# Attention's weights prepared beside the wavelet, and the last quarter of rows re-laid inside attention

### What is the reference?

```python
for _ in range(3):
    cur, h, v, d = _dwt2(cur)
    details.append((h, v, d))
...
rec = _idwt2(rec, h * w[:, 0, None, None], v * w[:, 1, None, None], d * w[:, 2, None, None])
...
query = unit_projection(jnp.einsum('bsd,ed->bse', x, Wq) + bq)
keys = unit_projection(jnp.einsum('bsd,ed->bse', x, Wk) + bk)
values = unit_projection(jnp.einsum('bsd,ed->bse', x, Wv) + bv)
x_k = bind(keys, values)
s = jnp.cumsum(x_k, axis=1)
out = unbind(s, query)
...
h = _L0_tok_ref(x, ...)
h = h + _L0_attn_ref(_layernorm(h, axis=-1), ...)
```

### What was edited?

The weights' loads, their products with the Fourier matrix and the copies out of PSUM move into the wavelet stage (`AttentionPreparation`): SyncE loads them behind the wavelet's constants, TensorE multiplies in two PSUM banks, ScalarE instead of VectorE copies the products. The preparation block is gone. The wavelet stage re-lays three quarters and makes the statistics of two; attention's block re-lays the last quarter, and VectorE makes the statistics of blocks 4 to 7 there, ahead of its first sum of squares. `rstd` and `offset` are made in two halves, the second one inside attention's first two blocks. The kept weights lie in tensors that outlive the wavelet stage (`AttentionWeights`).

```diff
-    def block(self, dve, rows, mv, i):
-        base = self.PER * i + 1
+    def block(self, dve, rows, mv, i, turn=None):
+        base = self.PER * (i if turn is None else turn) + 1
         dve.wait_ge(self.done, base)
         dve.memset(self.tick[:, 0:1], 0.0).then_inc(self.done, 1)
         for t in range(BT):
@@ -98,8 +98,8 @@
         dve.wait_ge(self.done, base + 2 * BT + 2)
         dve.tensor_scalar(mv[:, ds(BT * i, BT)], self.mean_var[:], 1.0, None, ALU.mult).then_inc(self.done, 1)
-    def finish(self, dve):
-        dve.wait_ge(self.done, self.PER * NB + 1)
+    def finish(self, dve, blocks=NB):
+        dve.wait_ge(self.done, self.PER * blocks + 1)
 def split_matmuls(pe, out, weights, moving, first=True, last=True):
...
+        self.set = sem("attn_constants_set")
+    def load(self, sp, a):
+        w = self.w
+        for dst, src in ((self.w_raw[:], a["w_qkv"].rearrange("(w k p) d -> p w k d", w=3, p=P)),
+                         (self.fourier[:], a["fourier"].rearrange("(k p) f -> p k f", p=P)),
+                         (self.inv_raw[:], a["inverse"].rearrange("(k p) d -> p k d", p=P)),
+                         (self.b_raw[:], a["b_qkv"].rearrange("(k p) w -> p k w", p=P)),
+                         (self.alt_cols[:], a["alt_cols"]), (w.alt_row[:], a["alt_row"]),
+                         (w.tri[:], a["tri"]), (w.ones[:], a["ones"])):
+            sp.dma_start(dst, src).then_inc(self.loaded, 16)
+    def project(self, pe):
+        pe.wait_ge(self.loaded, 16 * self.w.LOADS)
+        for n in range(3 * KT):
+            w, mt = n // KT, n % KT
+            if n >= 2:
+                pe.wait_ge(self.kept, 2 * (n - 1))
+            for k in range(KT):
+                mm = pe.matmul(self.p_w[n % 2][:, 0:self.w.NF], self.w_raw[:, w, k, mt * P:(mt + 1) * P], self.fourier[:, k], start=(k == 0), stop=(k == KT - 1))
+            mm.then_inc(self.projected, 1)
+        for part in range(3):
+            for k in range(KT):
+                lhs = self.alt_cols[:, :] if part == 2 else self.fourier[:, k, part * P:(part + 1) * P]
+                mm = pe.matmul(self.p_b[:, 4 * part:4 * part + 4], lhs, self.b_raw[:, k], start=(k == 0), stop=(k == KT - 1))
+        mm.then_inc(self.biases, 1)
+    def keep(self, act):
+        act.wait_ge(self.loaded, 16 * self.w.LOADS)
+        act.activation(self.w.inv_hi[:], self.inv_raw[:], ACT.Copy).then_inc(self.inv_high, 1)
+        for n in range(3 * KT):
+            w, mt = n // KT, n % KT
+            act.wait_ge(self.projected, n + 1)
+            act.activation(self.w.w_nyq[:, mt, w:w + 1], self.p_w[n % 2][:, D:D + 1], ACT.Copy).then_inc(self.kept, 1)
+            act.activation(self.w.w_f[:, mt, w], self.p_w[n % 2][:, 0:D], ACT.Copy).then_inc(self.kept, 1)
+        act.wait_ge(self.biases, 1)
+        act.activation(self.w.b_f[:], self.p_b[:, 0:12].rearrange("p (a w) -> p a w", a=3), ACT.Copy).then_inc(self.kept, 1)
+    def constants(self, dve):
+        dve.memset(self.w.w_nyq[:, :, 3:4], 0.0).then_inc(self.set, 1)
+        dve.memset(self.w.eps[:, :], self.w.EPS).then_inc(self.set, 1)
+    def low(self, dve):
+        dve.wait_ge(self.inv_high, 1)
+        dve.tensor_tensor(self.w.inv_lo[:], self.inv_raw[:], self.w.inv_hi[:].bitcast(F32), ALU.subtract).then_inc(self.set, 1)
...
@@ -193,14 +289,16 @@
                 sp.dma_start(scale_out[:, :], consts["scale_out"]).then_inc(s_const, 16)
                 sp.dma_start(group[:, :], consts["group"]).then_inc(s_const, 16)
                 sp.dma_start(chip.ident[:, :], consts["ident"]).then_inc(s_const, 16)
-                for q in range(NQ):
+                attention.load(sp, consts)
+                for q in range(NQ - 1):
                     sp.wait_ge(s_row, 2 * (q + 1))
                     sp.dma_start(h_rows[ds(q * 4 * S, 4 * S), :].rearrange("(p r) c -> p r c", r=8), img[:, q]).then_inc(s_store[q], 16)
                     sp.wait_ge(s_store[q], 16)
                     t = q * 4 * TI
                     sp.dma_start(chip.h[:, t:t + 4 * TI, :],
                                  h_rows[ds(q * 4 * S, 4 * S), :].rearrange("(t p) c -> p t c", p=P)).then_inc(s_h[q], 16)
+                sp.wait_ge(s_h[NQ - 2], 16)
             @block.gpsimd
             def _(pool):
...
@@ -213,12 +311,14 @@
             @block.tensor
             def _(pe):
+                attention.project(pe)
                 pe.wait_ge(s_const, n_const)
                 pe.wait_ge(s_parts, 1)
                 pe.matmul(sums[:, :], group[:, :], parts[:].rearrange("p q w -> p (q w)"), start=True, stop=True).then_inc(s_sums, 1)
             @block.scalar
             def _(act):
+                attention.keep(act)
                 act.wait_ge(s_logit, 1)
                 act.activation(wts[:, :, 0:9], logits[:, :, 0:9], ACT.Exp).then_inc(s_exp, 1)
                 act.activation(wts[:, :, 9:10], logits[:, :, 9:10], ACT.Sigmoid).then_inc(s_exp, 1)
...
@@ -237,6 +337,7 @@
                     dve.wait_ge(s_dve, done)
                 stats.start(dve)
+                attention.constants(dve)
                 step(dve.memset(parts[:], 0.0))
                 for q in range(NQ):
                     dve.wait_ge(s_img[q], 16)
@@ -276,6 +377,7 @@
                     k += 1
                 settled()
                 dve.engine_nop().then_inc(s_parts, 1)
+                attention.low(dve)
                 dve.wait_ge(s_sums, 1)
                 def per_image(c):
...
@@ -344,9 +446,7 @@
                             dve.engine_nop().then_inc(s_half, 1)
                     if q >= 2:
                         statistics(q - 2)
-                statistics(NQ - 2)
-                statistics(NQ - 1)
-                stats.finish(dve)
+                stats.finish(dve, NB // 2)
                 settled()
...
@@ -471,63 +563,6 @@
         s_oh = sem("o_hi_ready")
         s_ol = sem("o_lo_ready")
-        with nc.sbuf_tensor("w_raw", [P, 3, KT, D], F32) as w_raw, nc.sbuf_tensor("fourier", [P, KT, NF], F32) as fourier, \
-                nc.sbuf_tensor("inv_raw", [P, 2, D], F32) as inv_raw, nc.sbuf_tensor("b_raw", [P, KT, 4], F32) as b_raw, \
-                nc.sbuf_tensor("alt_cols", [P, P], F32) as alt_cols, nc.Block() as block:
-            @block.sync
...
-            @block.scalar
-            def _(act):
-                act.wait_ge(s_var, 1)
-                act.activation(rstd[:, :], rstd[:, :], ACT.Sqrt).then_inc(s_std, 1)
-            @block.vector
-            def _(dve):
-                dve.tensor_scalar(rstd[:, :], chip.mv[:, :, 1], LN_EPS, None, ALU.add).then_inc(s_var, 1)
-                dve.wait_ge(s_std, 1)
-                dve.reciprocal(rstd[:, :], rstd[:, :]).then_inc(s_ready, 1)
-                dve.wait_ge(s_ready, 1)
-                dve.scalar_tensor_tensor(out=offset[:, :], in0=chip.mv[:, :, 0], scalar=-1.0, in1=rstd[:, :], op0=ALU.mult, op1=ALU.mult).then_inc(s_prep, 1)
...
@@ -549,9 +584,15 @@
         nyq_z = sb("nyq_z", [P, BT])
         split = WeightSplit(nc, ctx, sem, a, scratch, "_a", 0, E * NJ // 2, 4)
+        groups = [slice(0, NT // 2), slice(NT // 2, NT)]
         with nc.Block() as block:
             @block.sync
             def _(sp):
+                last = slice(NTOK - 4 * S, NTOK)
+                sp.dma_start(scratch["h_rows"][last, :].rearrange("(p r) c -> p r c", r=8), chip.h[:].rearrange("p (q r) c -> p q r c", q=4)[:, 3]).then_inc(s_rows, 16)
+                sp.wait_ge(s_rows, 16)
+                sp.dma_start(chip.h[:, NT - 4 * TI:NT, :], scratch["h_rows"][last, :].rearrange("(t p) c -> p t c", p=P)).then_inc(s_last, 16)
                 sp.wait_ge(s_zero, 1)
                 sp.dma_start(scratch["xn"][NTOK:NTOK + BLK, :].rearrange("(n p) d -> p n d", p=P), zeros[:, :].unsqueeze(1).to_broadcast([P, BT, D])).then_inc(s_zeroed, 16)
@@ -633,6 +674,10 @@
             @block.scalar
             def _(act):
+                def roots(g):
+                    act.wait_ge(s_var, g + 1)
+                    act.activation(rstd[:, groups[g]], rstd[:, groups[g]], ACT.Sqrt).then_inc(s_std, 1)
                 def rows(i, first=False):
                     if not first:
                         act.wait_ge(s_tr, KT * i)
@@ -697,6 +742,8 @@
                         columns(i + 2, 1)
                     high(i, first)
+                roots(0)
+                act.wait_ge(s_off, 1)
                 rows(0, first=True)
                 for kt in range(KT):
                     columns(0, kt)
@@ -706,8 +753,10 @@
                 spectra(0, 0)
                 magnitudes(0)
                 reciprocals(0)
+                roots(1)
                 body(0, 0, first=True)
                 body(1, 1)
+                act.wait_ge(s_off, 2)
                 with act.Fori(1, NB // 2 - 1, 1) as n:
                     body(2 * n, 0)
                     body(2 * n + 1, 1)
...
@@ -721,6 +770,17 @@
             @block.vector
             def _(dve):
                 stats.start(dve)
+                late_stats.start(dve)
```

(75 more changed lines are left out.)

### What does the profiler show before the change?

One profiled execution on the slowest core, in us unless ns is written; L12 is line 12 of the kernel. 1 busy time (PEld: TensorE's weight loads), 2 busy tenths in 40 slices (PEclk: granted clock), 3 DMA queues, 4 the chain that ended last, 5 costly groups with the idle time before them and its releaser, 6 DMA issues. The chain is left out here.

```text
span 2016.4 us, 29846 instructions
## 1 busy us (share of the span) xinstructions
PE 1604.4 (80%) x9792; PEld 1354.7 (67%) x9792; DVE 1498.2 (74%) x2965; ACT 1015.7 (50%) x1671; POOL 379.9 (19%) x299
## 2 busy tenths in 40 slices
PE   0017877384999969999999999939997488986998
PEld 0014444373888859999999999924553378875887
DVE  8954899856787747777777777748999377775676
ACT  0007888341444425444444444428886355453776
POOL 0210000003730012434333343210000142340000
PEclk9997788656999989999999999969998699998999
DMA  5233334241674575345525254330000100000001
GB/s 148 79 136 117 128 139 145 105 143 38 136 180 156 150 282 164 75 123 169 167 59 166 59 165 118 66 94 0 0 0 0 47 1 0 0 0 1 12 31 42
DMA packets 104274, 183.63 MB, mean 91 GB/s; under 512 B 27409, under 2 KB 82449, under 8 KB 99553
## 3 DMA queue, kind: packets, MB, share of 16 engines
q1 hardware_dynamic: 87136, 161.69, 24.5%
q0 software_dynamic: 17024, 20.53, 6.0%
HBM read 269.41 MB, written 70.14 MB: 168 GB/s over the span
## 5 line engine op out<-in xcount | busy, mean ns | idle before, releaser
L110 PE MATMUL p_r<-xs_hi,w_r 128*128 128x256 f32 x1248 | 355.3, 285 | 1.4 <-DVE xs_lo L1809 1.4
L112 PE MATMUL p_r<-xs_hi,w_r 128*128 128x256 f32 x1248 | 351.8, 282 | 0.0
L111 PE MATMUL p_r<-xs_lo,w_r 128*128 128x256 f32 x1248 | 351.7, 282 | 0.0
L110 PEld LDWEIGHTS p_r<-xs_hi,w_r 128*128 128x128 f32 x1248 | 235.7, 189 | 1.8 <-DVE xs_lo L1809 1.8
L111 PEld LDWEIGHTS p_r<-xs_lo,w_r 128*128 128x128 f32 x1248 | 235.8, 189 | 0.0
L112 PEld LDWEIGHTS p_r<-xs_hi,w_r 128*128 128x128 f32 x1248 | 235.6, 189 | 0.0
L1781 ACT ACTIVATE lin_r<-p_r,b 128x256 f32<-128x256 f32 x312 | 130.2, 468 | 147.4 <-issue 127.1
L1683 POOL DMA_INDIRECT h_acc<-y_out,slot_token x78 | 127.6, 1636 | 358.0 <-ACT y_out L1769 314.1
L1993 PE MATMUL p_j<-xa,wm_f 128*128 128x512 f32 (+1 forms) x384 | 168.8, 597 | 1.8 <-ACT gate L2083 1.8
L1836 DVE SCALAR_TENSOR_TENSOR g_r<-p_r,b,lin_r 128x256 f32<-128x256 f32 x156 | 68.3, 479 | 89.0 <-ACT lin_r L1781 89.0
L596 PE MATMUL p_j<-x_full,w_f 128*128 128x512 f32 x192 | 107.6, 722 | 31.8 <-ACT x_full L648 25.8
(11 more groups left out here) (388 smaller groups left out, 4703.4 us busy)
## 6 DMA issues: line engine op xcount, KB each, us to landing
w_r<-w_split SPq DMA_DIRECT2D x78, 2048.0 KB
w_r<-w_split SPq DMA_DIRECT2D x39, 1024.0 KB
w_split<-chunk_a SPq DMA_DIRECT2D x16, 1024.0 KB, 5.0
w_split<-chunk_s SPq DMA_DIRECT2D x16, 1024.0 KB, 4.1
chunk_a<-in_w SPq DMA_DIRECT2D x16, 512.0 KB, 3.8
chunk_s<-in_w SPq DMA_DIRECT2D x16, 512.0 KB
b<-in_b_out SPq DMA_DIRECT2D x39, 128.0 KB, 2.0
h<-in_x SPq DMA_DIRECT2D x4, 1024.0 KB, 8.0
```

The costliest lines, as they stand in the source:

```text
L110: pe.matmul(out, w_hi, m_hi, start=(first and k == 0), stop=False)
L111: pe.matmul(out, w_hi, m_lo, start=False, stop=False)
L112: mm = pe.matmul(out, w_lo, m_hi, start=False, stop=(last and k == n - 1))
```

### How fast was the old version?

| what | value |
|---|---|
| time, median of 3 runs | 2016.55 us (2016.07 to 2017.08) |
| the profiled execution's own time | 2018.23 us |
| its span in the profile | 2016.4 us |
| busy, share of the span | PE 80%, DVE 74%, ACT 50%, POOL 19% |
| granted TensorE clock, mean | 0.92 |

### What did the forecast say?

Nothing was taken as busy enough to be a limit; a chain of waits sets the time. 2016.55 - 28.4 (waits) + 1 (given back) = about 1989 us, range 1983 to 1996; faster 0.96.

### What happened to the run time?

New time over old: 0.9843, so faster.

The changed kernel takes 1986.41 us (median of 4 runs, 1985.67 to 1986.8) where the kernel before takes 2016.82 us (median of 4): a ratio of 0.9843, 95% interval 0.9831 to 0.9855, or 30.4 us less (31.7 us by the ratio, which is not taken from the two medians). The profiled executions have spans of 1984.7 and 2016.4 us, 31.7 us apart.

What follows compares the result with a forecast made beforehand.

Steps and rivals of the forecast that it cites:

- The chain of waits: Ahead of attention's first block: ScalarE starts it near 119.3 instead of 147.7 us, 28.4 us gone.
- The moved work was hidden: Before attention's first sum of squares: last quarter's trip, some 10 us, and statistics, about 4, fit VectorE's 24.77 us idle gap.
- The way to slower that the prediction feared most: Attention without preparation just ahead: TensorE at half clock, some 9 us for each of four stretches, about 2025 us; slower 0.02.
- the microsecond that was to be given back inside attention: Attention's first blocks: second root, reciprocal and offset, plus two small memsets, cost together about 1 us.
- the clock: TensorE in attention, clock 0.75: may add or take a few us as it meets other work.
- the rival: Later-root run, attention: table load's new place gives the further 3 us; moving it back gives about 1989 us; no chance stated.

### Why was the prediction right, and which term it mis-sized?

The prediction was that the time falls from 2016.55 to about 1989 us, within 1983 to 1996; 1986.41 us was measured, where the kernel before took 2016.82 beside it.

**The chain of waits was the main cause, and its size was right.** The prediction took 28.4 us out of the waits ahead of attention's first block. That block opens with ScalarE's first normalization, which moved from 147.67 to 119.14 us, 28.53 us, and that is most of the gain of 30.4 us. It has two halves, which can be read off the timelines: the variances start 13.66 us earlier (130.86 to 117.20), since the wavelet's barrier no longer waits for the last quarter's trip and its statistics, and the 14.7 us between the finished offset (132.95) and the end of the weights' preparation (147.67) are gone.

**Each half was also run alone.** With only the weights prepared beside the wavelet, the first normalization came 14.51 us earlier and the kernel took 15.8 us less; with only the last quarter of the rows and half of the statistics moved (the late rows), it came 10.72 us earlier and the kernel took 9.7 us less. The weights' half alone was worth its wait of 14.7 us; the rows' half was worth less than its 13.66, so together they bring more than the sum of 25.23 us. In that run the root and offset stood behind the preparation instead of beside its loads: attention's block opened at 134.91 us and the first normalization followed 2.04 us later, at 136.95. The preparation itself, loads and products, took 1.1 us longer there. These two are nearly all of the missing 3.3 us.

**The moved work was hidden, as predicted.** With the change, the last quarter's trip takes 11.0 us (store issued at 117.09, first statistics at 128.10) and the statistics behind it 4.1 us, ending at 132.2, where the first sum of squares comes at 144.13. VectorE's idle time ahead of that sum shrank from 24.77 to 11.73 us: it was the room that the work moved into. The weights' products were done at 43.7 us on engines that had nothing else to do. The way to slower that the prediction feared most, attention at half the clock for want of the preparation just ahead of it, did not come: the granted clock was 0.77 over the 50 us from 119 us on, against 0.76 over those from 147.5 before.

**Mis-sized: the microsecond that was to be given back inside attention.** The prediction added 1 us for a second root and offset. At block 1's sum of squares (VectorE's step on each block) the lead over the kernel before had indeed shrunk from 28.43 to 27.60 us: the root and its table load (1.28 us) stand between blocks 0 and 1, and TensorE waited there 7.58 us instead of 6.05. But the load was moved, not added. Before the change ScalarE loads a table ahead of the square root of block 1's magnitudes:

```profile
194.97 1.28 ACT L665 ACT_TABLE_LOAD   x1
196.26 1.48 ACT L665 ACTIVATE mag<-mag 128x1536 f32<-128x1536 f32 x1
```

With the change the second root (L679) has loaded it, and that square root (L710) follows without a load:

```profile
152.52 1.06 ACT L720 ACTIVATE rec<-rec 128x1024 f32<-128x1024 f32 x1
153.59 1.28 ACT L679 ACT_TABLE_LOAD   x1
154.89 0.22 ACT L679 ACTIVATE rstd<-rstd 128x16 f32<-128x16 f32 x1
...
165.29 2.06 ACT L686 ACTIVATE xn<-h,offset,rstd 128x256 f32<-128x256 f32 x4
167.25 1.48 ACT L710 ACTIVATE mag<-mag 128x1536 f32<-128x1536 f32 x1
```

The Trainium skill, "ScalarE: Activation LUTs", section "What ACT_TABLE_LOAD costs", gives about 1283 ns for the load and a drain of about 1380 ns more for a switch to a different set. The trace agrees on the load and shows no drain: the load follows at 153.59 us on an activation that started at 152.52 and took 1.06, and the root starts 1.30 us after the load's start. At block 2 the lead was 30.37 us, and at attention's end 31.72: instead of 1 us given back, 3.2 us were gained, and 1.7 in a second profile of the same kernel.

**What was gained there is TensorE's clock.** The prediction had named the clock as good for a few microseconds either way, and left it out of the sum. In attention the runs of 16 projections begin after a pause of TensorE (4.11 us of idle time in block 2), at the lower level of its clock, and go on at the full one. These are the last 8 projections of block 1 and the runs of 16 of blocks 2 to 4 in TensorE's timelines, of the kernel before

```profile
185.62 6.08 PE L596 MATMUL p_j<-x_full,w_f 128*128 128x512 f32 x8 [6.05 <-ACT keys_queries L661]
...
204.87 10.14 PE L596 MATMUL p_j<-x_full,w_f 128*128 128x512 f32 x16 [4.11 <-ACT x_full L648]
...
232.29 10.08 PE L596 MATMUL p_j<-x_full,w_f 128*128 128x512 f32 x16 [3.42 <-ACT x_full L648]
...
259.66 10.05 PE L596 MATMUL p_j<-x_full,w_f 128*128 128x512 f32 x16 [4.57 <-ACT x_full L648]
```

and of the changed one:

```profile
158.72 5.37 PE L637 MATMUL p_j<-x_full,w_f 128*128 128x512 f32 x8 [7.58 <-ACT keys_queries L706]
...
175.85 8.79 PE L637 MATMUL p_j<-x_full,w_f 128*128 128x512 f32 x16 [4.11 <-ACT x_full L693]
...
201.93 9.40 PE L637 MATMUL p_j<-x_full,w_f 128*128 128x512 f32 x16 [4.43 <-ACT x_full L693]
...
228.62 9.71 PE L637 MATMUL p_j<-x_full,w_f 128*128 128x512 f32 x16 [4.42 <-ACT x_full L693]
```

The matmuls are the same; the windows (stretch, length, busy us of PE, PEld, DVE, ACT and POOL, granted clock, DMA share, GB/s) around block 2's projections show what differs. Before the change, beginning at 204.87:

```profile
204.00:208.00 4.00, 3.13 (x4) 1.51 (x5) 3.73 (x4) 4.00 (x5) 0.00 (x0) 0.50 0.55 164
208.00:212.00 4.00, 4.00 (x7) 1.55 (x6) 4.00 (x5) 1.74 (x4) 0.00 (x0) 0.63 0.00 0
```

and after it, beginning at 175.85:

```profile
176.00:180.00 4.00, 4.00 (x6) 1.74 (x7) 3.86 (x6) 3.45 (x4) 0.00 (x0) 0.60 0.53 162
180.00:184.00 4.00, 4.00 (x10) 1.71 (x9) 4.00 (x5) 3.18 (x6) 0.00 (x0) 1.00 0.00 0
```

0.50 is 1.2 GHz and 1.00 is 2.4. If the clock rose once in each stretch of mixed figures, 0.60 puts the rise with the change some 3.4 us behind the first projection, and 0.63 some 6.1 us behind it before the change. These are estimates; 2.7 us more at the full instead of half the clock are worth 1.35 us, which is the difference between 10.14 and 8.79.

Added up over all of attention's projections, the shorter matmuls are the whole of what attention gained, in each kernel (us less than in the first profile of the kernel before):

| kernel | all projections | attention, from its first normalization |
|---|---|---|
| change | 3.27 | 3.19 |
| change, second profile | 1.77 | 1.67 |
| change, second root put behind block 1's magnitudes | 1.74 | 1.65 |
| late rows alone | 1.32 | 1.19 |
| weights alone | 0.20 | 0.21 |

What is left over for the second root and offset is 0.1 us, where the prediction had put 1. It is 0.1 us with the root at the later place too, so the rival, that the gain is time saved on ScalarE by the new place of the root's table load, falls. That the clock can do this by itself was shown on the kernel before: with 27 useless matmuls in TensorE's pauses in attention's first two blocks, and nothing else, the granted clock was 1.00 where it had been 0.50 as block 2's projections ran, their run took 7.13 us instead of 10.14, and attention ended 6.95 us earlier. The prediction named no direction for the clock; that it added to the gain was not foreseen.

The Trainium skill, "TensorE: Matmul & The Clock Gate", section "What's actually happening", says that the lower level is the default and that activity releases it. The same section of the Trainium skill says that the number of matmuls at the lower level varies between runs of one kernel. The two profiles of the changed kernel bear that out (8.79 and 9.40 us for block 2's run); those of the kernel before show no such difference (10.14 and 10.14).

**Left open.** Attention was shorter by 1.2 to 3.2 us in every kernel with the late rows and by 0.2 us with the weights alone. What in the late rows shifts the blocks against the clock was not isolated; the root's place may have a share in it, since block 2's run took 9.88 us with the later root, in one profile. And two profiles of a kernel are too few to give the gain a mean.

### What carries over to other kernels?

A stage that opens with weight preparation and closes with a round trip through DRAM can be shortened by about the waits in its chain: read when the first consumer starts and which single wait holds it, and see whether an earlier stage or the consumer's own idle time has room. Size such a change by the start of that consumer, and carry the two halves together, since each can be what the other hides behind. Where TensorE pauses in every block, keep an allowance of a few microseconds apart from the sum for the clock, test it with useless matmuls in the pauses, and add up the matmuls' durations before explaining the rest by the change. Before a table load is charged to a change, look whether a later load falls away for it.

### What did the runs show of the hardware?

- In this loop a gain from the clock does not repeat itself per block; it dies away. With the change the runs of 16 projections took 8.79, 9.40, 9.71, 9.86 and 9.94 us: each shortfall against 10.0 us is about half of the one before. In the second profile they took 9.40, 9.71, 9.86, 9.94 and 9.98 us, the same series begun one step later. Without the change they stayed at 10.0 to 10.1, with the sums of squares 27.3 to 27.4 us apart from block to block, in both profiles.
- What is gained on the way is kept: over those five blocks the runs are 2.62 us shorter (47.70 against 50.32), and attention's 252.44 us stayed 3.19 us under those of the kernel before.
- The part behind attention, unchanged in all kernels, took 1613.1 us in the first two profiles and 1615.5 to 1626.7 in the others. Differences of a few microseconds between kernels were safer to read at the end of the stage in question than in the whole time.
